# Smaller last routing groups, split slot arithmetic and split first expert loads in a gated cross-attention kernel with a mixture-of-experts tail

## Chip, cores, metric

One core of one Trainium2 chip runs one program. The metric is the device time in microseconds of one launch; the kernel before takes 1301.46 us (median of 3 runs, 1300.9 to 1302.6).

## What is computed

Two layers on 16 batches of 256 tokens, width 256, 16 heads. Layer 0 is cross attention with a mask and a quantised feed-forward block. Layer 1 is cross attention and a mixture of 32 experts, of which each token takes one. The change touches layer 1's second half only:

```python
C = int(math.ceil(CAPACITY_FACTOR * T / E))            # 160 slots for each of 32 experts
logits = xt @ w_router
probs = jax.nn.softmax(logits, axis=-1)
top1 = jnp.argmax(probs, axis=-1)
gate = jnp.take_along_axis(probs, top1[:, None], axis=1)[:, 0]
onehot = jax.nn.one_hot(top1, E, dtype=jnp.int32)
pos = jnp.cumsum(onehot, axis=0)[jnp.arange(T), top1] - 1
accepted = pos < C
slot = jnp.where(accepted, top1 * C + pos, E * C)
buf = jnp.zeros((E * C + 1, H), dtype=x.dtype).at[slot].set(xt)
...
y = jnp.einsum('ecf,efh->ech', jax.nn.silu(g) * u, w_down)
out_tok = y.reshape(E * C, H)[jnp.clip(slot, 0, E * C - 1)]
return (xt + jnp.where(accepted[:, None], out_tok * gate[:, None], 0.0)).reshape(B, S, H)
```

## The kernel before, in words

Each engine has its own program in order, written out by hand, and semaphores tie them. Layer 1 runs over stages `s` of 16 steps `k`, one step for each head. In stage `s` the engines work on the exponentials and the value products of batch `s` (`pe_scores_t` L352, `act_exp` L732, `pe_av` L369), on the scores and row maxima of batch `s + 1` (`pe_scores` L331, `dve_max` L989), and on the tail of batches `s - 1` (heads, output projection, residual, layer norm: `pe_heads`, `pe_out`, `dve_tail_norm` L1068) and `s - 2` (transpose `pe_xm` L442, router `pe_router` L450, logits `act_logits` L804). The maxima of a batch go through GpSimd in two halves (`pool_maxima` L1517), are transposed by TensorE (`pe_maxima` L343), copied by ScalarE and written by a DMA that ScalarE issues (`act_maxima` L747). The second half of batch `s` does this at `k` = 0 (GpSimd) and `k` = 2 (TensorE and ScalarE) of stage `s`, and the transposed scores of heads 8 to 15 of that batch need it.

Routing is done for groups of batches (`GROUPS` L31: four, four, four, three and one). The last batch of a group starts it, in stage `s` = that batch + 2: `dve_route_a` and `act_route` at `k` = 7, `dve_route_b` at 8, `dve_route_hot` at 9 (one-hot rows and their sums `CN`), `pe_ranks` L460 at 13, `dve_route_c` at 14, `dve_route_slots` L1138 at 15. The last writes the slot numbers `SLS`. In the next stage GpSimd issues one indirect DMA for each 128 tokens (`pool_scatter` L1532, `scatters` L1541), which writes their rows, with token number and gate value behind them, to `bufd` in HBM. The rows of a group lie in one of two tiles, `XMS[:, g % 2]`. For the last two groups the scatters stand one behind the other in GpSimd's program: six for the group of three batches, then two.

When all scatters have landed and all `out` rows are written, SyncE issues the rows of the first eight experts (`sp_expert_rows` L1686: for each four experts one `XR` tile with the 32 last slots of each, and one `XE` tile for each expert), all on the semaphore `d_xe[q % 2]`, and then weights 12 to 15. TensorE meanwhile runs a fixed number of spare matmuls that nothing reads (`pe_warm` L596), then takes the experts one by one:

```python
            pe.wait_ge(s_pos, 5)
            pe_warm(5, 58)
            pe_turn(0)
```

`pe_turn` waits for the rows (L605: all five loads of the first four experts) and transposes them; `pe_gate_up`, `pe_expert_down` and `pe_rest_down` are the products; `act_turn`, `act_gate`, `dve_expert` and `dve_expert_out` stand between; GpSimd adds the results to `out` (`pool_expert_out` L1586).

## Time and profile before

| | us |
|---|---|
| median of 3 runs | 1301.46 (1300.9 to 1302.6) |
| the profiled execution, its own time | 1307.5 |
| its span, first to last instruction | 1306.2 |
| TensorE busy in the span | 1222.5 (94%) |
| VectorE, ScalarE, GpSimd busy | 896.4, 709.9, 480.2 |

The profiled execution is 6.0 us longer than the median of the runs, and its span is 1.3 us shorter than its own time. Times in the rows are from the span's start. TensorE takes a float32 matmul in two passes, so a spare matmul of 128 columns counts as two in the trace. The mean granted TensorE clock of the span is 0.984 of full speed. Layer 1's stages end near 1169 us and the experts run from 1184 us to the end.

### The profile page before, as it was taken

The numbers are of one execution on the slowest core, as the hardware profiler recorded it, in microseconds if no ns is written. First come the engines' busy times: TensorE is split into PE (matmuls) and PEld (weight loads), VectorE is DVE, ScalarE is ACT, GpSimd is POOL, SyncE is SP. The second block draws the span as 40 slices with busy tenths as digits, with TensorE's granted clock in tenths as the row PEclk, the third lists the DMA queues.
The fourth block names the chain that finished last, engine by engine and source line by source line (L and its number), as shares of the span: only waits on it lengthen the run. The fifth ranks groups of instructions, "written<-read, shape, count | busy, mean of one in ns | idle before, by whom it ended". The sixth has DMA issues, their size and how long they took to land.

```text
span 1306.2 us, 25224 instructions
## 1 busy us (share of the span) xinstructions
PE 1222.5 (94%) x9297; PEld 861.3 (66%) x9297; DVE 896.4 (69%) x2673; ACT 709.9 (54%) x1194; POOL 480.2 (37%) x675
## 2 busy tenths in 40 slices
PE   6799999999999989999999988999999999889998
PEld 5466666676767654444458765677676776478987
DVE  2687667886687646589999855777868777542333
ACT  1355565555655538889864416566566665522221
POOL 5344334443343100067000433334643643323555
PEclk8899999999999999999999998999999999899999
DMA  5523334233432041000004643355464342137983
GB/s 156 146 71 94 95 96 122 87 89 100 127 91 67 11 130 49 1 1 1 1 1 146 181 126 108 110 153 141 128 174 122 116 138 59 50 136 223 314 202 39
DMA packets 121941, 137.23 MB, mean 105 GB/s; under 512 B 12881, under 2 KB 116427, under 8 KB 121797
## 3 DMA queue, kind: packets, MB, share of 16 engines
q1 hardware_dynamic: 112176, 126.25, 32.7%
q0 software_dynamic: 7296, 8.15, 3.4%
q8 instruction: 74, 1.21, 0.4%
q10 hardware_dynamic: 2346, 1.22, 0.4%
q14 instruction: 49, 0.40, 0.1%
HBM read 58.42 MB, written 27.36 MB: 66 GB/s over the span
## 4 chain that ended last, share of the span: by engine, by line
PE 54%; DVE 6%; issue 4%; ACT 3%; POOL 1%; SPq 1%; ACTq 0%; DMA 0%; POOLq 0%; DVEq 0%
PE PS L576 14%; PE PS L380 5%; PE PS L622 5%; PE PS L363 4%; PE PS L320 4%; PE PS L339 4%; PE PS L590 3%; PE PS L438 2%; PE PS L631 2%; PE PS L412 2%; PE PS L327 2%; PE PS L599 1%; ACT P L737 1%; DVE NM L1001 1%; PE PS L456 1%
## 5 line engine op out<-in xcount | busy, mean ns | idle before, releaser
L737 ACT ACTIVATE P<-PS 128x512 f32<-128x512 f32 x512 | 302.8, 602 | 172.9 <-PE PS L366 100.8
L998 DVE CUSTOM_DVE_ANT_0 MX<-PS,NQ 128x256 bf16<-128x256 f32 x512 | 192.6, 418 | 67.8 <-PE PS L339 67.5
L363 PE MATMUL PS<-QS,KS 99*128 99x256 bf16 x1024 | 227.9, 276 | 8.7 <-ACT P L737 7.6
L1001 DVE TENSOR_REDUCE NM<-PS 128x2 f32<-128x512 f32 x256 | 173.8, 686 | 73.8 <-PE PS L339 70.6
L339 PE MATMUL PS<-KS,QS 96*128 96x256 bf16 x1024 | 199.4, 277 | 24.2 <-DVE NM L998 14.2
L339 PEld LDWEIGHTS PS<-KS,QS 96*128 96x128 bf16 x1024 | 87.3, 98 | 92.2 <-issue 27.8
L380 PE MATMUL PS<-P,V 128*32 128x256 f32 x2048 | 140.6, 393 | 1.5 <-ACT P L737 1.5
L363 PEld LDWEIGHTS PS<-QS,KS 99*128 99x128 bf16 x1024 | 95.4, 99 | 55.7 <-ACT P L737 22.3
L366 PE MATMUL PS<-NK,identb 128*128 128x256 bf16 x512 | 127.9, 274 | 0.0
L576 PE MATMUL PS<-XNT,wup 128*128 128x512 f16 x576 | 124.9, 379 | 0.0
L576 PEld LDWEIGHTS PS<-XNT,wup 128*128 128x128 f16 x576 | 56.2, 98 | 67.4
L380 PEld LDWEIGHTS PS<-P,V 128*32 128x32 f32 x2048 | 54.2, 111 | 51.7 <-issue 27.7
L1590 POOL DMA_INDIRECT out<-YE,IT x40 | 61.6, 1541 | 66.8 <-DVE YE L1410 50.5
L1397 DVE TENSOR_TENSOR HE<-PS,SI 128x320 f32<-128x320 f32 x32 | 15.7, 492 | 80.7 <-PE PS L622 66.2
L783 ACT ACTIVATE V<-PS 128x512 f32<-128x512 f32 x32 | 19.1, 597 | 92.1 <-PE PS L412 78.2
L1524 POOL CAST NP<-NM 128x16 bf16<-128x16 f32 x64 | 17.6, 275 | 132.4 <-DVE NM L998 71.3
L590 PE MATMUL PS<-wdn,G 128*128 128x256 f16 x576 | 65.1, 275 | 0.7 <-DVE G L1307 0.7
L576 PE MATMUL PS<-XNT,wgt 128*128 128x512 f16 x288 | 62.5, 379 | 1.0 <-DVE XNT L1264 1.0
L590 PEld LDWEIGHTS PS<-wdn,G 128*128 128x128 f16 x576 | 56.7, 99 | 8.7 <-DVE G L1307 1.6
L320 PE MATMUL PS<-XNT 128*128 128x256 f32 x256 | 60.7, 380 | 0.4 <-ACT XNT L776 0.4
L1515 POOL TENSOR_TENSOR ST<-ST,mhalf 128x2 f32<-128x2 f32 x32 | 22.4, 700 | 102.6 <-DVE ST L1028 102.4
L366 PEld LDWEIGHTS PS<-NK,identb 128*128 128x128 bf16 x512 | 50.5, 99 | 11.0
(233 smaller groups left out, 2478.5 us busy)
## 6 DMA issues: line engine op xcount, KB each, us to landing
KS<-PP SPq DMA_DIRECT2D x192, 128.0 KB, 3.0
QS<-PP SPq DMA_DIRECT2D x192, 128.0 KB, 2.5
WH<-in_wex SPq DMA_DIRECT2D x16, 768.0 KB
WG<-in_wex SPq DMA_DIRECT2D x10, 768.0 KB
bufd<-bias_row SPq DMA_DIRECT2D x5, 1032.0 KB, 12.2
XE<-bufd SPq DMA_DIRECT2D x32, 129.0 KB
XB<-in_x SPq DMA_DIRECT2D x16, 256.0 KB, 3.0
CT<-in_ctxT SPq DMA_DIRECT2D x16, 256.0 KB, 3.3
```

Source lines behind the costliest of these rows:

```text
L320: ins = tensor.matmul(PS[:, bk, 256 * mt:256 * mt + 256], w[:, k, 128 * mt:128 * mt + 128], src[:, k, :], start=(k == 0), stop=(k == 1))
L339: ins = tensor.matmul(PS[:, bk, 256 * qt:256 * qt + 256], t.QS[b % 3][0:96, h, 128 * qt:128 * qt + 128], t.KS[b % 3][0:96, h, :], start=Tr ...
L363: ins = tensor.matmul(o, t.KS[b % 3][0:99, h, 128 * kt:128 * kt + 128], t.QS[b % 3][0:99, h, :], start=True, stop=(L == 1))
L366: ins = tensor.matmul(o, identb[:, :], t.NK[b % 4][:, kt, :], start=False, stop=True)
L380: ins = tensor.matmul(PS[32 * i:32 * i + 32, ob, 256 * (g % 2):256 * (g % 2) + 256], t.V[b % 3][:, kt, h, :], t.P[h % 8][:, kt, :], start= ...
L576: ins = tensor.matmul(PS[:, 2 * (i % 3) + half, :], w[:, wp, k, 128 * mt:128 * mt + 128], XH[:, k, 1024 * n + 512 * xp:1024 * n + 512 * xp ...
L590: ins = tensor.matmul(PS[:, bk, 256 * tt:256 * tt + 256], GH[:, k, c:c + 128], wdn[:, wp, k, :], start=(j == 0), stop=(j == 17))
L622: ins = tensor.matmul(PS[:, bk, 160 * mt:160 * mt + 160], WG[e % 16][:, i, k, 128 * mt:128 * mt + 128], XET[q % 2][:, k, j, :], start=(k = ...
L737: scalar.activation(t.P[h % 8][:, :, :], PS[:, h % 2, :].rearrange("p (k n) -> p k n", k=2), ACT.Exp).then_inc(s_ex, 1)
L998: ins = vector.tensor_tensor_reduce(t.MX[:, 2 * (h % 2) + qt, :], PS[:, bk, 256 * qt:256 * qt + 256], t.NQ[b % 4][:, qt, :], -1.0, 1.0e30, ...
L1001: ins = vector.tensor_reduce(nm[:, :, h], PS[:, bk, :].rearrange("p (t n) -> p t n", t=2), X, ALU.max, negate=True)
L1590: gpsimd.indirect_dma_start(out=a["out"], out_offset=bass.IndirectOffsetOnAxis(ap=IT[j % 4][:, 0:1], axis=0), in_=YE[j % 4][:, :], in_offs ...
```

## The change

`GROUPS` becomes four, four, four, two, one and one. Groups no longer alternate between the two tiles: `LIES` gives each its tile and its place in it, and `SCATTERED` and `BEFORE` the counts that go with them. The slot arithmetic is cut in two functions, one (`dve_route_rows`) at `k` = 13 ahead of the ranks, with what does not need them, and one with three operations behind them. TensorE's ranks wait for one `CN` less. The scatters of the third group go at other steps. For batch 15 the second half of the maxima moves from step 2 to step 4 on TensorE and ScalarE. ScalarE runs one Silu on a dummy value early. The rows of the first four experts have semaphores of their own, and ScalarE issues two of them; SyncE issues the next five and four weights only when the first two loads have landed. The spare matmuls ahead of the experts go from 58 to 30.

```diff
-GROUPS = [(0, 4), (4, 4), (8, 4), (12, 3), (15, 1)]
+GROUPS = [(0, 4), (4, 4), (8, 4), (12, 2), (14, 1), (15, 1)]
+LIES = {0: (0, 0), 1: (1, 0), 2: (0, 0), 3: (1, 0), 4: (1, 4), 5: (0, 0)}
+SCATTERED = {0: 128, 1: 128, 2: 256, 3: 192, 4: 224, 5: 288}
+BEFORE = {2: SCATTERED[0], 3: SCATTERED[1], 4: SCATTERED[1], 5: SCATTERED[2]}
+def rows_at(L, s):
+    return 4 if (L, s) == (1, NB - 1) else 2
...
+        d_xf = [sem(f"d_xf{i}") for i in range(4)]
+        def own_rows(g):
+            buf, at = LIES[g]
+            return XMS[:, buf, at:at + 2 * GROUPS[g][1], :]
+        def rows_in(j):
+            q, i = divmod(j, 5)
+            if q == 0:
+                return (d_xf[0], 32) if i in (0, 4) else (d_xf[i], 16)
+            return d_xe[q % 2], 80 * (q // 2 + q % 2)
...
-            pe.wait_ge(s_cn, n + 1)
+            pe.wait_ge(s_cn, n)
...
-            if 0 <= s < NB and k == 2:
+            if 0 <= s < NB and k == rows_at(L, s):
                 pe_maxima(L, s, 1)
...
-            pe.wait_ge(s_pos, 5)
-            pe_warm(5, 58)
+            pe.wait_ge(s_pos, 6)
+            pe_warm(5, 30)
...
+            scalar.activation(gates[:, 1:2], gates[:, 0:1], ACT.Silu)
+            act.wait_ge(d_sc[0], SCATTERED[5])
+            act.wait_ge(d_sc[1], SCATTERED[4])
+            act.wait_ge(d_base, 16 * NB)
+            for e in (1, 3):
+                scalar.dma_start(XE[e][:, :], bufd[C * e:C * e + 128, :]).then_inc(d_xf[e], 16)
             act_turn(0)
...
+        def dve_route_rows(g):
+            dve.wait_ge(*dve.last())
             vector.tensor_scalar(sl, rv, -float(C), float(C * E - 1), ALU.mult, ALU.add).then_inc(*dve.tick())
             vector.tensor_scalar(xms[:, :, D + 1], sm, tg[:, 3:4], None, ALU.mult)
             vector.tensor_copy(xms[:, :, D], NUM[:, 2 * b0:2 * b0 + w])
...
         def dve_route_slots(g):
             dve.wait_ge(*dve.last())
-            vector.tensor_scalar(ac, ac, -1.0e6, 1.0e6, ALU.mult, ALU.add).then_inc(*dve.tick())
+            vector.tensor_scalar(ac, ps, float(C), 1.0e6, ALU.is_gt, ALU.mult).then_inc(*dve.tick())
+            vector.tensor_tensor(sl, sl, ps, ALU.add).then_inc(*dve.tick())
             dve.wait_ge(*dve.last())
             vector.tensor_tensor(SLS[:, 2 * b0:2 * b0 + w], sl, ac, ALU.add).then_inc(s_sl, 1)
...
-            dve.wait_ge(d_xe[q % 2], 80 * (q // 2 + 1))
+            dve.wait_ge(*rows_in(j))
...
         def scatters(s, k):
-                at = 16 * (s - (b0 + nb + 1)) + k - (16 if g < 4 else 15)
-                step = 2 if g < 3 else 1
-                if at >= 0 and at % step == 0 and at // step < 2 * nb and g < 4:
-                    found.append((g, at // step))
-                if g == 4 and at == 0:
+                at = 16 * (s - (b0 + nb + 1)) + k - 16
+                when = {0: range(0, 16, 2), 1: range(0, 16, 2), 2: (0, 2, 4, 6, 8, 9, 10, 11)}.get(g, range(2 * nb))
+                if g < len(GROUPS) - 1 and at in when:
+                    found.append((g, when.index(at)))
+                if g == len(GROUPS) - 1 and at == -1:
                     found += [(g, i) for i in range(2 * nb)]
...
-            for e in range(8):
+            for e in (0, 2):
+                sp_expert_rows(e)
+            sp.wait_ge(d_xf[0], 32)
+            for e in range(4, 8):
                 sp_expert_rows(e)
```

The first place is VectorE's program for the last group, from the sums `CN` to the slot numbers `SLS`. Before:

```order
L1127 TENSOR_TENSOR CN<-CN,CS 128x32 [waits s_dve]
L1134 TENSOR_TENSOR OHF<-PS,OHB 128x64 [waits s_rk]
L1136 TENSOR_REDUCE RS<-OHF 128x2 [waits s_pos]
L1143 TENSOR_SCALAR RS<-RS 128x2
L1145 TENSOR_SCALAR RS<-RS 128x2 [waits s_dve]
L1146 TENSOR_TENSOR RS<-RS 128x2
L1148 TENSOR_TENSOR RS<-RS 128x2 [waits s_dve]
L1149 TENSOR_SCALAR XM_122<-RS,tg 128x2
L1151 COPY XM_122<-NUM 128x2
L1153 TENSOR_SCALAR RS<-RS 128x2 [waits s_dve]
L1155 TENSOR_TENSOR SLS<-RS 128x2 [waits s_dve]
```

And now:

```order
L1158 TENSOR_TENSOR CN<-CN,CS 128x32 [waits s_dve]
L1176 TENSOR_SCALAR RS<-RS 128x2
L1177 TENSOR_SCALAR XM_122<-RS,tg 128x2
L1179 COPY XM_122<-NUM 128x2
L1165 TENSOR_TENSOR OHF<-PS,OHB 128x64 [waits s_rk]
L1167 TENSOR_REDUCE RS<-OHF 128x2 [waits s_pos]
L1187 TENSOR_SCALAR RS<-RS 128x2 [waits s_dve]
L1188 TENSOR_TENSOR RS<-RS 128x2
L1190 TENSOR_TENSOR SLS<-RS 128x2 [waits s_dve]
```

Eight operations behind the ranks have become three, and three of the others stand ahead of them.

The second place is GpSimd's program from the middle of stage 14 on (`DMA bufd` is a scatter, `CAST NP` begins the maxima of batch 15's heads 8 to 15, `ST` is the layer norm's power of a batch). Before:

```order
L1537 DMA bufd<-XM_122,SLS 5120x258 x2
L1515 TENSOR_TENSOR ST_124<-ST_124,mhalf 128x2 [waits s_evar]
L1537 DMA bufd<-XM_122,SLS 5120x258 x2
L1524 CAST NP<-NM_115 128x2x8 [waits s_ntr,s_mx]
L1526 TENSOR_TENSOR NR<-NM_115,NP 128x16 [waits s_pool]
L1528 CAST NP<-NR 128x2x8 [waits s_pool]
L1530 TENSOR_TENSOR NP<-NR,NP 128x2x8 [waits s_pool]
L1515 TENSOR_TENSOR ST_124<-ST_124,mhalf 128x2 [waits s_evar] x2
L1537 DMA bufd<-XM_122,SLS 5120x258 [waits s_xm,s_sl]
L1537 DMA bufd<-XM_122,SLS 5120x258 x5
L1537 DMA bufd<-XM_122,SLS 5120x258 [waits s_xm,s_sl]
L1537 DMA bufd<-XM_122,SLS 5120x258
```

And now:

```order
L1574 DMA bufd<-XM_122,SLS 5120x258 x4
L1552 TENSOR_TENSOR ST_124<-ST_124,mhalf 128x2 [waits s_evar]
L1561 CAST NP<-NM_115 128x2x8 [waits s_ntr,s_mx]
L1563 TENSOR_TENSOR NR<-NM_115,NP 128x16 [waits s_pool]
L1565 CAST NP<-NR 128x2x8 [waits s_pool]
L1567 TENSOR_TENSOR NP<-NR,NP 128x2x8 [waits s_pool]
L1552 TENSOR_TENSOR ST_124<-ST_124,mhalf 128x2 [waits s_evar]
L1574 DMA bufd<-XM_122,SLS 5120x258 [waits s_xm,s_sl]
L1574 DMA bufd<-XM_122,SLS 5120x258 x3
L1552 TENSOR_TENSOR ST_124<-ST_124,mhalf 128x2 [waits s_evar]
L1574 DMA bufd<-XM_122,SLS 5120x258 [waits s_xm,s_sl]
L1574 DMA bufd<-XM_122,SLS 5120x258
```

Behind these twelve stands one more pair of scatters, the last group's. Two scatters no longer stand between `ST` and the maxima, four of the last eight now stand ahead of the last `ST`, and only two wait for the last group.

The third place is where the first experts' rows are issued. SyncE before:

```order
L1694 DMA XR_142<-bufd 128x1x258 [waits d_base,d_sc1,d_sc0]
L1697 DMA XE_134<-bufd 128x258
L1697 DMA XE_135<-bufd 128x258
L1697 DMA XE_136<-bufd 128x258
L1697 DMA XE_137<-bufd 128x258
L1694 DMA XR_143<-bufd 128x1x258
L1697 DMA XE_138<-bufd 128x258
```

And now:

```order
L1732 DMA XR_142<-bufd 128x1x258 [waits d_base,d_sc1,d_sc0]
L1735 DMA XE_134<-bufd 128x258
L1735 DMA XE_136<-bufd 128x258
L1732 DMA XR_143<-bufd 128x1x258 [waits d_xf0]
L1735 DMA XE_138<-bufd 128x258
```

The loads of experts 1 and 3 (`XE_135`, `XE_137`) have left SyncE's program, for ScalarE's ahead of its first `XET` copy, and the next five wait.

## Rows read from the trace of the kernel before

**Rows 1.** The page: its first line and the engines' busy times

```profile
span 1306.2 us, 25224 instructions
PE 1222.5 (94%) x9297; PEld 861.3 (66%) x9297; DVE 896.4 (69%) x2673; ACT 709.9 (54%) x1194; POOL 480.2 (37%) x675
```

**Rows 2.** Chain that ended last, from routing to experts: start us, us, what

```profile
1169.48 6.63 PE PS L599 x57
...
1178.09 6.40 PE PS L599 x55
1184.50 0.23 PE PS L607 x2
```

**Rows 3.** Stretches: busy time of each engine (instructions), TensorE's granted clock, DMA share, GB/s

```profile
1008.00:1012.00 4.00, 2.63 (x27) 1.69 (x29) 3.90 (x10) 1.97 (x4) 0.56 (x2) 1.00 0.01 3
1132.00:1136.00 4.00, 2.52 (x28) 1.11 (x25) 3.39 (x8) 2.68 (x5) 3.21 (x5) 1.00 0.09 32
1136.00:1140.00 4.00, 3.13 (x20) 1.82 (x24) 0.00 (x0) 2.06 (x5) 0.48 (x3) 0.62 0.29 101
1180.00:1184.00 4.00, 4.00 (x39) 4.00 (x37) 0.00 (x0) 0.00 (x0) 0.00 (x0) 1.00 0.87 241
1185.00:1306.20 121.20, 114.88 (x844) 103.38 (x844) 43.97 (x152) 29.48 (x73) 61.65 (x40) 0.99 0.74 198
```

**Rows 4.** Timeline, last group's slots: start us, us, instruction, [idle before <-releaser]

```profile
1168.58 0.19 DVE L1127 TENSOR_TENSOR CN<-CN,CS 128x32 bf16<-128x32 bf16 x1
1169.20 0.23 DVE L1134 TENSOR_TENSOR OHF<-PS,OHB 128x64 f32<-128x64 f32 x1 [0.43 <-issue]
1169.46 0.22 DVE L1136 TENSOR_REDUCE RS<-OHF 128x2 f32<-128x64 f32 x1
1170.72 0.16 DVE L1155 TENSOR_TENSOR SLS<-RS 128x2 int32<-128x2 f32 x1
```

**Rows 5.** Timeline, first and last of the eight slot operations, group of three

```profile
1164.65 0.17 DVE L1143 TENSOR_SCALAR RS<-RS 128x6 f32<-128x6 f32 x1
...
1165.61 0.17 DVE L1155 TENSOR_TENSOR SLS<-RS 128x6 int32<-128x6 f32 x1
```

**Rows 6.** Timeline of GpSimd, first and last of the last eight scatters

```profile
1166.56 1.05 POOL L1537 DMA_INDIRECT bufd<-XM,SLS  x1 [3.92 <-DVE SLS L1155]
...
1175.59 0.97 POOL L1537 DMA_INDIRECT bufd<-XM,SLS  x1 [0.30 <-issue]
```

**Rows 7.** Timeline of SyncE's issues ahead of the experts

```profile
1164.76 0.40 SPq L1672 DMA_DIRECT2D out<-XNT  x1
1178.00 0.66 SPq L1694 DMA_DIRECT2D XR<-bufd  x1
1178.71 1.86 SPq L1697 DMA_DIRECT2D XE<-bufd  x4
```

**Rows 8.** DMA issues of 128 KB by line: count, KB each, median us to landing

```profile
KS<-PP SPq DMA_DIRECT2D x192, 128.0 KB, 3.0
QS<-PP SPq DMA_DIRECT2D x192, 128.0 KB, 2.5
```

**Rows 9.** Timeline, second half of batch 15's maxima

```profile
1134.31 0.67 DVE L1001 TENSOR_REDUCE NM<-PS 128x2 f32<-128x512 f32 x1
1135.56 0.21 POOL L1524 CAST NP<-NM 128x16 bf16<-128x16 f32 x1
1136.77 0.27 PE L348 MATMUL PS<-identb,NP 128*24 128x128 bf16 x2 [1.84 <-POOL NP L1530]
```

**Rows 10.** Timeline, ScalarE routing the group of three; the first Silu's table load

```profile
1155.61 0.22 ACT L808 ACTIVATE LG<-PS 128x64 f32<-128x64 f32 x1 [2.14 <-PE PS L456]
1156.72 0.36 ACT L814 ACTIVATE EX<-OHF 128x192 f32<-128x192 f32 x1 [0.89 <-DVE OHF L1106]
...
1186.34 1.28 ACT L937 ACT_TABLE_LOAD   x1
1188.13 2.34 PE L622 MATMUL PS<-XET,WG 128*128 128x160 f32 x16
```

More of the change, by code:

```diff
@@ L446, in pe_xm @@
             g, at, _ = GROUP_OF[b]
-            src = XM0 if L == 0 else XMS[:, g % 2, 2 * at:2 * at + 2, 0:D]
+            src = XM0 if L == 0 else own_rows(g)[:, 2 * at:2 * at + 2, 0:D]
             pe_transpose4(src, bk).then_inc(s_xmp, 1)
@@ L828, in act_slot @@
                 act_exp(L, s, k)
-            if 0 <= s < NB and k == 2:
+            if 0 <= s < NB and k == rows_at(L, s):
                 act_maxima(L, s, 1)
@@ L1071, in dve_tail_norm @@
             g, at, _ = GROUP_OF[b]
-            st, out = (STE0, XM0[:, :, :]) if L == 0 else (STE1, XMS[:, g % 2, 2 * at:2 * at + 2, 0:D])
+            st, out = (STE0, XM0[:, :, :]) if L == 0 else (STE1, own_rows(g)[:, 2 * at:2 * at + 2, 0:D])
             if k == 11:
@@ L1136, in dve_route_c @@
             vector.tensor_reduce(ps, ohf, X, ALU.add).then_inc(*dve.tick())
+        def dve_route_rows(g):
+            b0, nb = GROUPS[g]
+            w = 2 * nb
+            sm, rv, sl = RS[:, 1, 0:w], RS[:, 2, 0:w], RS[:, 4, 0:w]
+            xms = own_rows(g)
+            dve.wait_ge(*dve.last())
+            vector.tensor_scalar(sl, rv, -float(C), float(C * E - 1), ALU.mult, ALU.add).then_inc(*dve.tick())
+            vector.tensor_scalar(xms[:, :, D + 1], sm, tg[:, 3:4], None, ALU.mult)
+            dve.wait_ge(s_num, 1)
+            vector.tensor_copy(xms[:, :, D], NUM[:, 2 * b0:2 * b0 + w])
         def dve_route_slots(g):
@@ L1140, in dve_route_slots @@
             w = 2 * nb
-            sm, rv, ps, sl, ac = (RS[:, i, 0:w] for i in range(1, 6))
-            xms = XMS[:, g % 2, 0:w, :]
-            vector.tensor_scalar(sl, rv, -float(C), float(C * E - 1), ALU.mult, ALU.add).then_inc(*dve.tick())
+            ps, sl, ac = (RS[:, i, 0:w] for i in range(3, 6))
             dve.wait_ge(*dve.last())
-            vector.tensor_scalar(ac, ps, float(C), None, ALU.is_le).then_inc(*dve.tick())
+            vector.tensor_scalar(ac, ps, float(C), 1.0e6, ALU.is_gt, ALU.mult).then_inc(*dve.tick())
             vector.tensor_tensor(sl, sl, ps, ALU.add).then_inc(*dve.tick())
-            dve.wait_ge(*dve.last())
-            vector.tensor_tensor(sl, sl, ac, ALU.mult).then_inc(*dve.tick())
-            vector.tensor_scalar(xms[:, :, D + 1], sm, tg[:, 3:4], None, ALU.mult)
-            dve.wait_ge(s_num, 1)
-            vector.tensor_copy(xms[:, :, D], NUM[:, 2 * b0:2 * b0 + w])
-            dve.wait_ge(*dve.last())
-            vector.tensor_scalar(ac, ac, -1.0e6, 1.0e6, ALU.mult, ALU.add).then_inc(*dve.tick())
             dve.wait_ge(*dve.last())
@@ L1221, in dve_slot @@
                         dve_route_hot(GROUP_OF[s - 2][0])
+                    if k == 13:
+                        dve_route_rows(GROUP_OF[s - 2][0])
                     if k == 14:
```

21 lines of the change are left out of this document (10 added, 11 removed).

## The prediction

> **What bounds the kernel now.** I read the page first: TensorE is busy for 94% of the span, no other engine for more than 69% [rows 1]. So time can only be won where TensorE waits or runs work that nothing needs. The stretches say where that is. From 1185 us to the end TensorE is busy for 114.88 of 121.20 us at a granted clock of 0.99, with the DMA engines at 0.74 [rows 3]: the experts are bound by TensorE, and they move as one block with the moment at which the first of them starts. The chain of waits then shows what sets this moment: from 1169.48 us it runs through the spare matmuls of `pe_warm`, 57 passes, some more, and 55 passes to 1184.49 us (58 matmuls are 116 passes), and the first expert's rows are taken at 1184.50 us [rows 2]. That is a fixed cover of 15.0 us over something else: the last group's slots, its scatters, and the landing of rows. I went through that path in the timeline.
>
> The last group's one-hot ranks are multiplied at 1169.20 us, the slot numbers are done at 1170.88 us [rows 4]. GpSimd is not ready for them: it began the six scatters of the group of three batches at 1166.56 us, and the last of the eight ends at 1176.56 us, one every 1.29 us (9.03 us between the first and the last start, over 7) [rows 6]. SyncE issues the first rows at 1178.00 us, 1.44 us later; the last `out` write was issued at 1164.76 us, 13 us before, so the scatters are what it waits for [rows 7]. The fourth `XE` load starts near 1180.1 us (1178.71 and three times 1.86 / 4). Loads of this size land 2.5 to 3.0 us after their issue starts [rows 8]. So the five loads that TensorE waits for are there at 1182.6 to 1183.1 us, and the spare matmuls, not the rows, end last, by some 1.5 us.
>
> **The change, part by part.** All times are sums within the profiled execution (span 1306.2 us, own time 1307.5 us); the median of the runs is 1301.46 us, 6.0 us less than that own time, and I take the difference over unchanged.
>
> *Groups of two, one, one.* Behind the last slot numbers only two scatters are left. The hand-over from slot numbers to the first scatter took 0.78 us in the group of three (1165.78 to 1166.56) [rows 5, 6]. From the last slot numbers to the end of the last scatter: 0.78 + 1.29 + 0.97 = 3.04 us, against 1176.56 - 1170.88 = 5.68 us now. Gain **2.64 us**. The two scatters of batch 14 have slot numbers by about 1165.3 us, are out of GpSimd by 1168.6 us, and are no obstacle. The four of the group of two go in stage 16, where GpSimd waits anyway.
>
> *Shorter slot arithmetic.* From the end of the reduce (1169.68 us) to the slot numbers (1170.88 us) it is 1.20 us for eight operations [rows 4]; in the group of three the eight took 1.13 us, 0.14 us each [rows 5]. Three are left, 0.45 us with the one wait: gain **0.75 us**. The three moved ahead cost 0.42 us behind `CN`, which ends at 1168.77 us, and so end at 1169.19 us, when the ranks were multiplied before: the earlier ranks (without the wait for `CN`) win nothing that I count. Bounds: 0.4 lost if they cost more, 0.1 gained.
>
> *The first rows.* TensorE's first expert now waits for `XR` and one `XE` only. SyncE issues `XR` 1.44 us after the last scatter, `XE` 0.71 us later [rows 7], and that lands 2.5 to 3.0 us after its issue; I take 2.75, the middle of the two rows. Sum 4.9 us behind the last scatter, against 1184.49 - 1176.56 = 7.93 us now: gain **3.03 us** (2.8 to 3.3). The cover: 30 spare matmuls are 60 passes of 0.116 us (6.63 / 57) [rows 2], 7.0 us, from about 1169.4 to 1176.4 us. By the terms so far the slot numbers are done at 1170.13 us, the last scatter ends at 1173.2 us and the rows land at 1178.1 us, so TensorE is bare for some 1.7 us, and it is the rows that end last. Rows 4 to 7, SyncE's other five loads and the four weights are held until then; they are first needed four and twelve experts later, at 3.2 us or more an expert, so I cost it at nothing. If that cover went, it would be the rows of expert 4 that are late.
>
> *Table load.* The load of Silu's table took 1.28 us at 1186.34 us, inside the first expert [rows 10]. TensorE took no harm: it was in the second expert's products from 1188.13 to 1190.47 us, and only then needs the first one's. Its early place lies in a wait of ScalarE. Zero.
>
> *Stages 14 and 15.* Two scatters stood in front of the maxima's first cast (1135.56 us), whose last input was there at 1134.98 us; TensorE then waited 1.84 us for them, with the scores of heads 3 and 4 queued behind [rows 9]. Now the scatters are done before and these scores stand ahead of the wait: up to 1.84 us saved. Two things give back: the group of two now routes in stage 15, between exponentials, where ScalarE waits for VectorE (0.89 us in the group of three [rows 10]), and its ranks take some 0.3 us of TensorE. I take the difference, **0.7 us**; bounds -0.5 (the wait is hidden otherwise) and 2.2 (with the clock, below).
>
> *Three full groups.* Each sheds two of eight slot operations, 0.28 us, in stages in which VectorE is busy for 3.90 of 4 us and TensorE for 2.63 [rows 3]: at most 0.84 us together. VectorE is not last all the time; I take half, **0.4 us** (0 to 0.84).
>
> Sum: 2.64 + 0.75 + 3.03 + 0.7 + 0.4 = 7.5 us. The median goes from 1301.46 to **1294.0 us**; the span of a profile like this one from 1306.2 to 1298.7 us.
>
> **The rivals.** *First: the clock falls as the spare matmuls are cut.* TensorE was busy for 2.52 of 4 us from 1132 us, with the wait of 1.84 us in it, and the next 4 us were granted 0.62, a mixture of its two levels of 2.4 and 1.2 GHz [rows 3]: a loss of 0.38 x 4 = 1.5 us. The bare time ahead of the first expert is nearly as long. Against it: 2.63 of 4 us at 1008 us was followed by nothing of the kind (1.00) [rows 3], and here 7 us without a gap come first. It would give 1294.0 + 1.5 = 1295.5 us. The Trainium skill, page "TensorE: Matmul & The Clock Gate", section "HAM oscillation — how this bites in real kernels", says that a wait for a DMA between bursts of matmuls can let the clock gate fall back to the half rate, so that the next burst starts slow. By that rule this change pays at the very place where it saves; the two rows of this trace point to different sides. Chance 0.20.
>
> *Second: the rows land later, since four loads are under way at once.* Two engines now issue together, and 0.53 MB moves before all four have landed instead of 0.26 MB for the first two. In the stretch from 1180 to 1184 us, which held such loads, 241 GB/s were moved [rows 3]; the 0.27 MB more take 1.1 us. It would give 1295.1 us. The Trainium skill, "DMA: Bandwidth & Descriptors", section "Issuing engines are not separate DMA queues", says that transfers of all issuing engines interleave on the same 16 DMA engines and that a second issuer saves issue time only. By that rule ScalarE's loads stretch the two that TensorE waits for. Chance 0.15.
>
> *Third: stage 15 keeps nothing*, because exponentials wait for routing: 0.7 and 0.4 are lost and 0.5 is paid: 1295.6 us. For it speaks the 0.89 us in rows 10; against it, that TensorE has value products to run at that step. Chance 0.10. *Its mirror:* the gap goes and the slow stretch behind it too, 1.5 us more: 1292.5 us, chance 0.07.
>
> *Fourth, slower than before: the clock falls at the first expert and stays down.* At the lower level TensorE does half its work, so 15 us at it eat the whole gain, and every further microsecond costs 0.5; 24 us would give 1294.0 + 12 = 1306.0 us. The experts are TensorE without a break [rows 3], which speaks against it. Chance 0.02. *No effect:* if what SyncE waits for were the `out` write, the shorter scatters would win nothing; 13 us against landings of 3 exclude it nearly [rows 7, 8]. With several of the mishaps above together the gain could fall under 2.6 us: 0.03 for both.
>
> **How the numbers follow.** The forecast has 0.43; with the cases at 1295.1 to 1295.6 and at 1292.5 it makes 0.95, all of them faster by over 2.6 us. A difference of 0.2% (2.6 us) is about what a measurement of this kernel can tell from none. The range reaches up to the two likeliest mishaps together with nothing from stage 15 (1294.0 + 1.5 + 1.1 + 0.7 = 1297.3) and down to the forecast with the upper bounds of stage 15 and of the full groups (1294.0 - 1.5 - 0.4 = 1292.1): 1292.0 to 1297.3 us. Faster 0.95, same 0.03, slower 0.02.
>
> **What would show it.** After the last group's slot numbers, two scatters, 3.0 us in all; three operations between reduce and slot numbers in 0.45 us; the chain of waits with a DMA or SyncE's queue, not a spare matmul, ahead of the first expert; TensorE bare there for 1 to 2 us; the first expert 7.5 us earlier, near 1177 us; the stretch from there to the end still 121 to 122 us long. A granted clock under 1.00 in the first 4 us of experts shows the first rival, a landing over 3.3 us after `XE`'s issue the second. The forecast is wrong if the first expert starts after 1180 us, or if the experts' stretch grows by over 1 us.

## The result, and the profile after

The changed kernel takes 1298.6 us (median of 12 runs, 1297.1 to 1302.0) against 1301.9 us of the kernel before beside it (12 runs, 1300.2 to 1308.6): the ratio is 0.9972, 95% interval 0.9960 to 0.9984. It is faster, by 3.3 us on the medians. Predicted were 7.5 us, and the range (1292.0 to 1297.3 us) does not hold it.

The page of the changed kernel, to set beside [rows 1]:

```profile
span 1297.4 us, 25132 instructions
PE 1215.1 (94%) x9242; PEld 856.7 (66%) x9242; DVE 895.4 (69%) x2680; ACT 710.4 (55%) x1196; POOL 481.3 (37%) x675
```

TensorE is busy for 7.4 us less, 6.5 of it by 28 spare matmuls fewer (56 passes of 0.116 us, [rows 2]), and its share is the same. Where it waits now is read from the chain that ended last, against [rows 2] (start us, us, what):

```profile
1157.65 3.94 PE PS L623 x20
...
1163.43 0.97 POOL bufd L1574
1164.40 0.30 issue
1164.71 3.63 DMA bufd<-XM,SLS
1168.36 0.66 SPq L1732
1169.02 0.05 issue
1169.07 4.45 DMA XE<-bufd
...
1173.57 0.69 PE PS L631 x2
...
1175.85 3.36 PE PS L646 x16
```

The chain has the form that I forecast: two scatters, SyncE's queue, a DMA, the first expert. It is the durations in it that are new. The scatter that starts at 1164.71 us is followed by SyncE 3.65 us later, where [rows 6, 7] had 2.41; the row load lands after 4.45 us, where I took 2.75; and the matmuls at either end run slowly: the 20 passes of line 623 in 3.94 us, where 0.116 us a pass makes 2.3, and the 16 products of line 646 in 3.36, where the chain has 2.18 for the same 16 one expert later.

The stretches say why (columns as in [rows 3]; TensorE's granted clock is the third number from the right):

```profile
1112.00:1156.00 44.00, 38.75 (x356) 27.06 (x354) 27.10 (x86) 23.36 (x48) 15.09 (x22) 1.00 0.32 115
1156.00:1160.00 4.00, 3.40 (x20) 3.43 (x21) 1.83 (x12) 2.08 (x4) 2.02 (x2) 0.71 0.43 162
1160.00:1164.00 4.00, 3.68 (x31) 3.55 (x30) 1.49 (x10) 0.35 (x2) 0.57 (x1) 0.87 0.08 28
1168.00:1172.00 4.00, 0.96 (x9) 0.77 (x7) 0.00 (x0) 0.00 (x0) 0.00 (x0) 0.91 0.55 139
1172.00:1176.00 4.00, 1.96 (x8) 1.56 (x9) 0.00 (x0) 0.89 (x3) 0.00 (x0) 0.50 0.28 56
1176.00:1180.00 4.00, 4.00 (x24) 4.00 (x23) 0.49 (x1) 1.09 (x3) 0.00 (x0) 0.73 0.97 313
1174.29:1297.37 123.08, 116.71 (x846) 104.81 (x844) 43.84 (x152) 28.59 (x72) 61.69 (x40) 0.97 0.74 199
```

The clock is whole through stages 14 and 15, where the kernel before had 0.62 [rows 3]. It is down to its lower level (1.2 of 2.4 GHz) for a while around the last batch's logits, and again from about 1171.5 us, after TensorE had been bare since 1168.95 us, until about 1178 us. The last group's slots, against [rows 4]:

```profile
1161.72 0.24 DVE OHF L1165
...
1161.98 0.23 DVE RS L1167
...
1162.23 0.17 DVE RS L1187
1162.40 0.07 DVE RS L1188
...
1162.49 0.17 DVE SLS L1190
```

From the end of the reduce to the slot numbers it is 0.45 us, as forecast.

**A second look at the kernel before.** Its profiled execution had taken 1307.5 us, 6 us over its median, so a difference between the two traces is not yet the change. Two more executions of it were profiled, `before_again` and `before_third`.

> The kernel before, unchanged, for a second profiled execution. If the clock of stages 14 and 15 falls to half twice again (windows 1124 to 1128 and 1136 to 1140 us at about 0.6) it belongs to the kernel; if it stays at 1.00 there, the 5.4 us between the two traces are a matter of one execution. The slow stretch at 745 to 750 us, 3.1 us long, should be gone if it was chance.

It took 1304.1 us. The slow stretch at 745 to 750 us was gone, and the clock fell again in stage 15, once, for 6.8 us.

> The kernel before again, for a third profiled execution: the first two were 5.9 and 2.5 us above its median. Theory (the clock falls in stages 14 and 15 in each execution, once or twice, 6.8 us in all): from the copy of batch 12's transposes to the end 209.8 to 211.0 us, as in the first two. Rival (in the common execution, near 1301.5 us, it does not fall there, which is why the medians are 3.3 us apart and the profiled executions 8.9): 206 us or less.

It took 1300.0 us. From batch 12's copy to the end it is 207.0 us, 1 us over the rival's figure, but its reason holds: in all this time, until the last 2 us, the clock does not fall (ScalarE's copies of the normed batches 12 to 16, counted from 1, so that the program's batch 15 is the 16th, as the measure of the stages, and the last scatter and SyncE's first issues of this trace):

```profile
1091.68 0.63 ACT L802 ACTIVATE XMT<-PS 128x512 f32<-128x512 f32 x1
1113.80 0.62 ACT L802 ACTIVATE XMT<-PS 128x512 f32<-128x512 f32 x1
1133.07 0.62 ACT L802 ACTIVATE XMT<-PS 128x512 f32<-128x512 f32 x1
1145.57 0.60 ACT L802 ACTIVATE XMT<-PS 128x512 f32<-128x512 f32 x1
1156.92 0.60 ACT L802 ACTIVATE XMT<-PS 128x512 f32<-128x512 f32 x1 [6.66 <-PE PS L327]
```
```profile
1168.29 0.97 POOL L1537 DMA_INDIRECT bufd<-XM,SLS  x1 [0.30 <-issue]
```
```profile
1170.71 0.66 SPq L1694 DMA_DIRECT2D XR<-bufd  x1
1171.42 1.86 SPq L1697 DMA_DIRECT2D XE<-bufd  x4
```

The same copies in the changed kernel:

```profile
1092.33 0.63 ACT L826 ACTIVATE XMT<-PS 128x512 f32<-128x512 f32 x1
1113.74 0.62 ACT L826 ACTIVATE XMT<-PS 128x512 f32<-128x512 f32 x1
1131.40 0.60 ACT L826 ACTIVATE XMT<-PS 128x512 f32<-128x512 f32 x1 [0.81 <-PE PS L351]
1144.52 0.60 ACT L826 ACTIVATE XMT<-PS 128x512 f32<-128x512 f32 x1
1155.86 0.60 ACT L826 ACTIVATE XMT<-PS 128x512 f32<-128x512 f32 x1 [6.97 <-PE PS L351]
```

The gaps between these starts repeat between traces to 0.02 us where the clock does not fall, so differences between them price an edit far better than the medians do. The five stretches of the tail, in us (before: `before_third`), with what the prediction made of each:

| stretch | before | after | gain | forecast |
|---|---|---|---|---|
| copy of batch 12 to copy of the last | 65.24 | 63.53 | 1.71 | 1.1 |
| last logits to the last scatter's start | 9.48 | 6.96 | 2.52 | 3.39 |
| last scatter's start to the first row issue | 2.42 | 3.65 | -1.23 | 0 |
| first row issue to the first expert's copy | 6.52 | 5.93 | 0.59 | 3.03 |
| first expert's copy to the end | 121.48 | 123.08 | -1.60 | 0 |
| sum | | | 1.99 | 7.5 |

(From the last copy to the last logits it is 1.89 us in both.) Against the forecast the two landings between the last scatter and the first expert lack 3.67 us, the clock behind it 1.60 and the way to the last scatter 0.87; stages 14 and 15 give 0.61 more. The first two profiled executions of the kernel before spent 68.99 and 67.73 us in the first row's stretch, 3.75 and 2.49 us more than the third, for their clock falls. The changed kernel had none there. That it loses some of these in its mean is the likely rest of the 3.3 us of the medians; how many of the executions of the kernel before fall there was not counted.

### The profile page after: what moved, and what is told of

Same layout as the page of the kernel before. It is cut to its first block, busy times and chain, and to the rows that moved or that the text cites. A ratio compares the mean times of both kernels' runs of the same rounds, so it can differ in the third digit from the quotient of the medians.

```text
span 1297.4 us, 25132 instructions
## 1 busy us (share of the span) xinstructions
PE 1215.1 (94%) x9242; PEld 856.7 (66%) x9242; DVE 895.4 (69%) x2680; ACT 710.4 (55%) x1196; POOL 481.3 (37%) x675
## 4 chain that ended last, share of the span: by engine, by line
PE 53%; DVE 6%; issue 4%; ACT 2%; POOL 2%; DMA 1%; SPq 1%; ACTq 0%; POOLq 0%; DVEq 0%
PE PS L600 14%; PE PS L646 5%; PE PS L404 5%; PE PS L387 4%; PE PS L344 4%; PE PS L363 4%; PE PS L614 3%; PE PS L462 2%; PE PS L655 2%; PE PS L436 2%; PE PS L351 2%; DVE NM L1033 1%; ACT P L761 1%; PE PS L480 1%; PE PS L445 1%
```

## The experiments

The kernel before ran at 1301.2 to 1301.6 us beside all of them. A ratio is against it; it is taken within each series, and differs from the quotient of the two medians by up to 0.15%, so kernels are compared by their ratios. "Behind the logits" is behind the start of the last `LG` copy.

**Stages 14 and 15.** `stage_only` is the kernel before with

```diff
-            if 0 <= s < NB and k == 2:
+            if 0 <= s < NB and k == (4 if (L, s) == (1, NB - 1) else 2):
...
+                if g == 2:
+                    if at in (0, 2, 4, 6, 8, 9, 10, 11):
+                        found.append((g, (0, 2, 4, 6, 8, 9, 10, 11).index(at)))
```

> The kernel before with the maxima of the last batch two k later on TensorE and ScalarE, and the third group's scatters at 0, 2, 4, 6, 8, 9, 10, 11; nothing else of the change. Theory (stages 14 and 15 carry the change's whole gain): the clock stays at 1.00 from 1112 to 1156 us, the norm of the last batch ends 5.4 us earlier than in the kernel before, and the run is 3 to 5 us faster than the kernel before, as fast as the whole change or faster. Rival (my forecast's term): 0.7 us faster. Rival (the clock of stages 14 and 15 fell in the profiled execution of the kernel before by chance, since that execution was 5.6 us longer than its median): no difference of over 0.5 us in the medians.

1300.4 us (12 runs), ratio 0.9988 (0.9973 to 1.0004): by the runs alone not told from no gain. Copy of batch 12 to the last: 63.58 us against 65.24, nearly all of it in one gap, batch 13 to 14, of 17.66 instead of 19.27 us. So the edit is worth 1.66 us in an execution without falls, not 5.4, which was what two disturbed executions seemed to say; and the forecast's 0.7 was too small. `stage_undone` is the changed kernel with the two edits put back:

> The changed kernel with the maxima of the last batch and the third group's scatters put back where the kernel before had them. Theory: the clock falls twice between 1120 and 1156 us again, and what is left (groups of two, one, one, the shorter arithmetic, the first rows) is worth 0.5 us or nothing: within 1 us of the kernel before, so 3 to 5 us slower than the changed kernel. Rival (stages 14 and 15 are chance of one profiled execution): as fast as the changed kernel, within 0.5 us.

1302.3 us (12 runs, 1297.6 to 1307.9), ratio 0.9998 (0.9983 to 1.0013). The median agrees with the theory, the trace only half: the clock fell once in stage 15, for 3.4 us, and the tail from batch 12's copy was 205.2 us, as long as the changed kernel's 205.0. Its runs spread over 10 us, as those of no other kernel here but `together17`; why, no trace tells. Its trace holds the price of the clock at the last ranks, below. `maxima_back` tells which of the two edits it is (it has the wide spare matmuls told below as well; this is the rest of its edit):

```diff
-    return 4 if (L, s) == (1, NB - 1) else 2
+    return 2
```

> The changed kernel with 12 spare matmuls of 512 columns, and the last batch's maxima back at k = 2; the third group's scatters keep their new steps. Theory (the scatters in GpSimd's queue are what made the maxima wait, and the move of the maxima by itself gives TensorE something to do meanwhile; each is worth about half): the wait of TensorE for GpSimd's NP is about 1.2 us against 1.84 before and 0.60 now, and from the 13th to the 14th batch's copy 18.5 us against 19.27 and 17.66. Rival (the scatters' steps alone do it): 17.7 us. Rival (the maxima alone do it): 19.3 us. The clock falls either in stages 14 or 15 or at the last logits, not in both.

1298.7 us (9 runs), ratio 0.9966 (0.9951 to 0.9982). The gap was 19.11 us: the second rival, the maxima's place makes 1.45 us of the 1.61 and the scatters' steps 0.16. (The clock fell 1 us before the gap's end, which can lengthen it by 0.5 us at most, so by the gap alone the maxima's place makes 0.95 to 1.45.) TensorE's wait, ahead of that fall, says the same: 1.08 us of its 1.24 come from the maxima's place. First in the changed kernel and then in this one, against 1.84 us in [rows 9]:

```profile
1129.85 0.27 PE L372 MATMUL PS<-identb,NP 128*24 128x128 bf16 x2 [0.60 <-POOL NP L1567]
```
```profile
1133.57 0.27 PE L372 MATMUL PS<-identb,NP 128*24 128x128 bf16 x2 [1.68 <-POOL NP L1568]
```

**The groups, and the slot arithmetic.** `groups_back` is the changed kernel with `GROUPS` as before (and its tables), and 50 spare matmuls as in `spare50`, with which it is compared.

> The changed kernel with 50 spare matmuls and the groups as before, three batches and one. Theory (the groups' term of my forecast holds): the last scatter starts 2.6 us later behind the last logits (9.6 instead of 6.95 us, or 8.5 if the clock does not fall at the ranks), because six scatters of the group of three stand ahead of the last two again, and the first expert starts as much later. Rival (two late lone scatters pay in the landing what they save in the queue, since the instruction fetch meets them): the landing is 2.4 us again instead of 3.5, so only 1.6 us of the 2.6 show at the first issue.

1296.9 us (10 runs), ratio 0.9966 (0.9951 to 0.9981), against 1297.9 us. The last scatter starts 8.78 us behind the logits instead of 6.95, the landing takes 2.42 us instead of 3.47, and between batches 14 and 16 the single batches cost 0.39 us (24.46 against 24.07). From batch 12's copy to the end: 203.16 against 202.88 us. Of 1.83 us at the last scatter's start the landing takes back 1.05 and the single batches 0.39. The largest term of the change that I had right by its mechanism, 2.64 us, is worth 0.3 us where it stands; the two kernels' ratios, 0.9966 and 0.9962, do not differ either. `slots_undone` puts the eight operations back (with wide spare matmuls):

> The changed kernel with 12 spare matmuls of 512 columns and the slot arithmetic as before. Theory: from the reduction of OHF to the last operation's end 1.20 us instead of 0.45 (my forecast's term), and the last scatter 0.75 us later behind the last logits, 7.7 us. Rival (GpSimd is late by itself, its queue waits 0.5 us between the slots and the first scatter): less than 0.4 us later.

Its reduce and its slot numbers:

```profile
1162.58 0.22 DVE L1168 TENSOR_REDUCE RS<-OHF 128x2 f32<-128x64 f32 x1
...
1163.65 0.16 DVE L1191 TENSOR_TENSOR SLS<-RS 128x2 int32<-128x2 f32 x1
```

1.01 us from the end of the one to the end of the other, where the kernel before took 1.20 and, in `before_third`, 1.19; no run shows why it is shorter here. Measured from `OHF`'s start, since the clock fell earlier in this execution, the last scatter comes 3.55 us behind it and 2.99 with the three operations: 0.56 us for the term of 0.75. The gap from batch 12 to 13 was 22.11 us, against 21.42 in every kernel with the short arithmetic and all full groups: 0.7 us for the term "three full groups" of 0.4. All of it comes from the third of these groups: the stages in which the first two route are as long before as after, to 0.01 us. Of the 0.7, 0.28 us come back between batches 15 and 16 (11.07 to 11.35).

**The clock ahead of the first expert.** `spare50`:

```diff
-            pe_warm(5, 30)
+            pe_warm(5, 50)
```

> The changed kernel with 50 spare matmuls ahead of the first expert instead of 30. Theory (the clock is what the cut of the spare matmuls costs): TensorE is bare for less than 1 us ahead of the first expert's transposes, the granted clock stays at 1.00 there, the first expert starts where it did (its rows' landing sets it, 4.45 us behind the issue), and the experts' stretch falls from 123.8 to about 121.9 us: about 2 us faster than the changed kernel, 1296.5 us on its median. Rival (the 20 more matmuls, 46.7 us of columns a thousand, end behind the landing): 50 matmuls last about 11.6 us from 1162 us and end near 1173.5, as the rows land; then the gain is under 1 us. Rival (the clock falls for another reason, the work at half speed ahead of the ranks): no difference at all.

1297.9 us (9 runs, 1293.4 to 1299.2), ratio 0.9962 (0.9949 to 0.9976). First expert's copy to the end: 121.49 us, against 123.08 with 30. In this trace the clock is whole from 1164 us through the first experts. In ten other kernels of this study, all with more spare work than the changed one, the stretch took 121.5 us (122.3 in `rows_alone`, whose second expert starts late). By these traces the cut to 30 costs 1.6 us, the sum of the first rival; the two ratios, whose intervals overlap, say 0.1%, or 1.3 us.

**The last ranks.** In all 13 profiled executions with the maxima moved, the clock fell for 3.4 us or more beginning between 1.0 us before and 1.5 us behind the last logits; in the five with the maxima at k = 2 it did not, but four of these fell in stage 14 or 15. What it costs is seen in the 10 spare matmuls ahead of the ranks, here in `stage_undone`, where the clock was whole, and then with it down, in `warm17`:

```profile
1161.89 2.48 PE L623 MATMUL PS<-ident,ones 128*128 128x128 f32 x20
```
```profile
1159.50 4.11 PE L623 MATMUL PS<-ident,ones 128*128 128x128 f32 x20
```

The ranks stand behind them, and the last scatter started 5.83 us behind the logits in `stage_undone` and 6.96 in the changed kernel: 1.13 us, lost at a place where the kernel before lost nothing, since its queue of eight scatters was the longer wait: in `stage_only` these 10 took 4.11 us too, and the last scatter still came 9.46 us behind the logits. `warm17` tries to keep the clock:

```diff
-                        pe_warm(5, 14)
+                        pe_warm(5, 17)
```

> The changed kernel with 12 spare matmuls of 512 columns ahead of the first expert, and 17 spare matmuls instead of 14 ahead of the last batch's transposes. Theory (the clock falls at the last logits because TensorE is bare for 0.9 us and twice 0.78 us there, where the kernel before had 0.27 us and twice 0.78): the first of these is down to 0.2 us, the clock stays at 1.00, the last scatter starts 5.8 us behind the last logits instead of 6.95, and the first expert is reached by the landing of the rows or by the 12 spare matmuls, 14.4 us behind the logits instead of 15.5. Rival (the fall is decided earlier, in stage 15, where the moved maxima leave TensorE thinner): the clock falls at the same place, 6.95 us.

1296.4 us (5 runs), ratio 0.9947 (0.9926 to 0.9968). TensorE was bare for 0.24 us there, and the clock fell all the same; the last scatter came at 6.97 us. In `stage_only` it had been bare for 0.27 us, as in the kernel before, and the clock fell too. This bare stretch is not the reason; what is stays open. `ranks_free` takes the 10 away instead:

```diff
-                    if s - 2 == NB - 1:
-                        pe_warm(5, 10)
-            pe_warm(5, 30)
+            pe_warm(5, 60)
```

> The changed kernel without the 10 spare matmuls ahead of the last batch's ranks, and 60 ahead of the first expert. Theory (in the changed kernel the clock falls at these 10 and they end 1.5 us behind the row that the ranks wait for): the last scatter starts 1.5 us earlier behind the last logits (6.95 us to 5.5 us) where the clock has fallen, and the last scatter's packets are through before the instruction fetch of 16 KB that ran beside them, so its landing takes 2.4 us instead of 3.3 to 3.6. Together 2.4 us earlier at the first issue. Rival (the ranks wait for VectorE's row anyway, as in the kernel before, where TensorE was bare for 0.6 us there): no gain at the scatters, a fall of the clock more at the experts. Rival for the landing: it stays 3.3 to 3.6 us with the fetch elsewhere.

1299.6 us (10 runs), ratio 0.9991 (0.9982 to 1.0001). Both parts of the theory come near, 5.82 us to the last scatter (5.5 expected) and 2.42 us to the issue, and yet nothing is gained over the changed kernel's 0.9972: with the clock down for 6.8 us, 60 spare matmuls end 18.7 us behind the logits, 5 us after the rows. A cover sized at the upper level is a wait at the lower.

**The last scatter's landing.** The DMA view of 1165 to 1168 us in the changed kernel (packets, MB, share; and the issue's landing):

```profile
q0 software_dynamic: 92, 0.18, 18.0%
q8 instruction: 1, 0.02, 2.6%
...
bufd<-XM,SLS POOLq DMA_INDIRECT x1, 3.6
```

One packet of instructions (16 KB, in the trace from 1165.90 us, 1.26 us long) moves among the last scatter's, and two of that scatter's packets follow it until 1167.82 us, where the others had ended at 1166.73. The trace has 73 such packets for 18,484 matmuls and weight loads, one for some 250, so they are taken here for TensorE's instructions. In the eleven traces with 30 or more spare matmuls of 128 columns and the clock up, three of them of the kernel before, this one starts 3.6 to 4.0 us behind the first of them. In the kernel before that was 2.2 us before the last scatter's start; with two scatters it meets the last one. `wide_spare` moves it:

```diff
-            pe_warm(5, 30)
+            for _ in range(12):
+                tensor.matmul(PS[:, 5, 0:512].rearrange("p (a n) -> p a n", n=128), ones[:, :], bc(ident[:, :], 1, 4), start=True, stop=True)
+            pe_warm(5, 2)
```

> The changed kernel with 12 spare matmuls of 512 columns and 2 of 128 in place of the 30 of 128: as much work for TensorE as 50, with a quarter of the instructions. Theory (TensorE's instruction fetch, one packet of 16 KB and about 1.1 us on one DMA engine, starts 3.9 us behind the first of these spare matmuls in every trace, and with the change that is when the last scatter's packets move: the packets of that engine wait behind it): the fetch moves behind the first experts' start, the last scatter lands 2.4 us behind its start as in the kernel before instead of 3.3 to 3.6, and the rows are issued 1 us earlier. Rival (two scatters alone land later than eight in a row for another reason, such as the descriptors' start): the landing stays at 3.3 to 3.6 us with no fetch beside it.

1294.55 us (4 runs, 1294.4 to 1296.5), ratio 0.9958 (0.9941 to 0.9974). The same view around its last scatters, 1163.3 to 1166.3 us, has no instruction packet, and SyncE issued 2.40 us behind the last scatter's start (1163.04 to 1165.44):

```profile
q0 software_dynamic: 96, 0.19, 18.5%
```

So 0.9 to 1.3 us of the last scatter's landing is the fetch. Over all traces, the landing is 2.40 to 2.42 us in the twelve where no fetch meets the last scatter, and 3.3 to 3.7 us in the six where one does.

**The rows.** `rows_before` restores the five loads on one semaphore, with 58 spare matmuls:

> The changed kernel with the first experts' rows as before: five loads from SyncE on one semaphore, none from ScalarE, nothing held back, 58 spare matmuls. Theory (the rows one by one save the four issues, and little else, since the landing of the changed kernel takes 4.2 to 4.5 us and not the 2.75 us that I took): the rows land 6.3 us behind the first issue as in the kernel before, against 4.9 to 5.2 us now, so the first expert starts 1.1 to 1.4 us later than in the kernel with 50 spare matmuls and the clock stays up; the medians differ by about 1.2 us. Rival (my forecast's term): 3.0 us. Rival (the four loads at once cost what the issues save): 0, within 0.3 us.

1298.6 us (10 runs), ratio 0.9973 (0.9958 to 0.9987), against 0.9962 of `spare50`; the intervals overlap. The first copy comes 7.41 us behind the first issue against 5.54, but half of the difference is the cover: by the trace the five rows have landed 5.95 us behind the first issue, 1.2 us before the last spare matmul ends. In `spare50` the two are there after 5.02 us. The early loads are worth 0.9 us. `rows_alone` keeps the second, third and fourth expert's loads back:

```diff
+            act.wait_ge(d_xf[0], 32)
             for e in (1, 3):
...
-            for e in (0, 2):
-                sp_expert_rows(e)
+            sp_expert_rows(0)
...
             sp.wait_ge(d_xf[0], 32)
+            sp_expert_rows(2)
```

> The changed kernel with 50 spare matmuls, the loads of experts 1, 2 and 3 held back until the first expert's two have landed. Theory (the landing's length is its own, 4.2 us, whatever is under way beside it): SyncE's wait for the two ends 5.0 us behind the first issue as with four under way. Rival (four at once share the DMA engines; my second rival): it ends at 3.5 to 4.0 us. In both the second expert starts late, so the time is no guide.

SyncE's queue (the line joins two `XE` issues, of which the second, expert 2's, stands behind the wait), and the landing that ends the wait, from the chain that ended last:

```profile
1170.87 0.66 SPq L1733 DMA_DIRECT2D XR<-bufd  x1
1171.58 4.11 SPq L1736 DMA_DIRECT2D XE<-bufd  x2
1175.73 0.57 SPq L1733 DMA_DIRECT2D XR<-bufd  x1
```
```profile
1171.58 3.77 DMA XE<-bufd
```

SyncE goes on at 1175.37 us, 4.50 us behind the first issue, against 5.03 in `spare50`, 5.18 in the changed kernel and 4.88 to 5.19 in all kernels with four loads under way in this order: two loads fewer gain 0.4 to 0.7 us, between the theory and the rival. My second rival's mechanism is there, at about half its price of 1.1 us. With `XR` alone beside it the load still lands after 3.77 us, not 2.75. `rows_order` lets both begin at once:

```diff
+            scalar.dma_start(XR[0][:, :], bufd.rearrange("(e c) d -> e c d", c=C)[0:4, 128:160, :]).then_inc(d_xf[0], 16)
             for e in (1, 3):
-            if j == 0:
+            if j == 0 and q:
```

> The changed kernel with 50 spare matmuls, and the loads in another order: ScalarE issues the four experts' rest (XR) first and then experts 1 and 3, SyncE experts 0 and 2, so the two loads for which the first expert waits are the first of two queues. Theory (the landing is long because what the first expert needs is issued 0.7 us late and shares the DMA engines with loads that nobody waits for yet): both have landed 3.5 us behind the first issue instead of 5.0; the 50 spare matmuls then end last (11.4 us), and the first expert starts no earlier than in the kernel with 50, the SyncE queue's own wait ends 1.5 us earlier. Rival (a landing takes its 4.2 us whatever is under way beside it): SyncE's wait ends 0.7 us earlier or less.

1297.2 us (10 runs), ratio 0.9974 (0.9964 to 0.9983). SyncE's wait ended 4.61 us behind the issue: 0.4 to 0.6 us of the 0.7, the rival. (With the same order it ended after 4.60 us in `together17`, but after 5.14 in `together`, so the gain is not steady.) The Trainium skill, "DMA: Bandwidth & Descriptors", section "Issuing engines are not separate DMA queues", says that a second issuing engine saves issue time and nothing else; this pair of runs agrees, as no more than the 0.71 us of `XR`'s issue is gained.

The trace also tells which load is the long one. `XE` of expert 0, first in SyncE's queue, had landed 2.00 us behind its issue; `XR`, first in ScalarE's, after 4.59 us. In `together` it is 2.16 and 5.13 us, and there the chain that ended last has `XR`; in the changed kernel the two `XE` that ScalarE issues land so (shortest, median, longest):

```profile
1167.26 5.12 DMA XR<-bufd
```
```profile
DMA to landing us min/median/max: 2.1/3.3/4.6
```

So an `XE` load out of `bufd` lands after 1.9 to 2.3 us where it is the first of its queue (twelve traces). `XR`, of the same 129 KB, takes 4.6 to 5.1 us, and the `XE` loads issued beside and behind it land only after 4.3 to 4.7 us. What sets `XR` apart is its shape: four pieces of 32 rows, one of each expert, where an `XE` is 128 rows in a piece. The semaphore gets one report at once and four late ones for an `XR`, and sixteen for an `XE`, as if four DMA engines moved the one and sixteen the other. That is an inference; no run gives `XR` another shape.

**Together.** Three of these edits at once, 9 wide spare matmuls:

> The changed kernel with three edits together: no spare matmuls ahead of the last batch's ranks, the spare matmuls ahead of the first expert 9 of 512 columns, and the four experts' rest (XR) loaded by ScalarE first while SyncE loads expert 0. Theory (each removes one of three waits that the traces showed: 1.1 us at the ranks, 1.0 us at the last scatter's landing, 0.5 us at the rows): last scatter 5.8 us behind the last logits, its landing 2.4, first expert 5.1 to 5.3 us behind the issue: 13.4 us from the last logits to the first expert's copy, against 15.5 with the wide spare matmuls alone; 1293 us on the median. Rival (the clock falls again at the experts, since TensorE's spare work ends 1 to 2 us early): the experts' stretch grows from 121.5 to 123 us and the kernel is as fast as the one with the wide spare matmuls alone, 1294.5.

1295.3 us (6 runs, 1293.3 to 1296.4), ratio 0.9940 (0.9919 to 0.9962): faster than the kernel before, and, as far as ratios of two series can tell (0.9960 to 0.9984 for the changed one), than the changed one. Two of the three waits went (5.83 us to the last scatter, 2.41 to the issue); the third did not, as `XR` took 5.1 us. The first copy comes 13.89 us behind the logits, the shortest here, although the clock was down for 6.8 us from the logits on. `together17` adds three spare matmuls ahead of the last transposes and one wide one:

> The kernel with all edits together, with 17 spare matmuls instead of 14 ahead of the last transposes and 10 of 512 columns instead of 9 ahead of the first expert. Theory: if the clock stays up at the ranks, the first expert's copy comes 13.3 to 13.9 us behind the last logits and the experts' stretch takes 121.5 us: 1293 to 1294.5 us, the fastest. Rival (without the spare matmuls at the ranks TensorE is bare for 1.5 us more there, and the clock falls all the same, for 6.8 us): as together, 1295 us.

1295.3 us (12 runs, 1293.8 to 1307.5), ratio 0.9951 (0.9931 to 0.9971), the clock down for 6.8 us as well: nothing more. Between these two and `wide_spare` the runs do not decide.

## Why the prediction was wrong

**The first rows** (3.03 us forecast). This is the step that failed: the landing of 2.75 us, and the reading that the spare matmuls, not the rows, end last. From the last scatter's end to the first expert I had 1.44 + 0.71 + 2.75 = 4.9 us; it was 2.67 + 0.71 + 4.45 = 7.8 us, as long as the 7.9 before. The 2.75 was taken from the landings of other loads of 128 KB [rows 8]. For an `XE` by itself it is not too short (1.9 to 2.3 us), but I left out `XR`, which is issued first, takes 4.6 to 5.1 us, and holds up what is issued with it; the four loads at once add 0.4 to 0.7 us. Why `XR` is slow is an inference from its shape.

By the same number I read that in the kernel before the rows are there 1.5 us ahead of the last spare matmul. In the profiled execution they had landed at 1184.00 us, 6.00 us behind the first issue and 0.5 us before the spare matmuls ended. And that cover of 15.0 us belonged to one execution: 116 passes of 0.116 us are 13.5 us, and that execution's chain has three gaps in it, of 1.2 us together:

```profile
1176.11 0.52 issue
...
1177.14 0.25 issue
...
1177.65 0.44 issue
```

In `before_again` and `before_third` it took 13.22 us without a gap, and the rows came last, by 1.6 and 1.3 us. The chain of the latter runs through them:

```profile
1172.85 3.87 DMA XE<-bufd
```

So the cut of the spare matmuls could gain nothing by itself: the wait under them was as long as they or longer. The 1.44 had been a scatter's landing that no fetch met. What is left of the term is 0.9 us, and the fetch eats it.

**Groups of two, one, one, and the arithmetic** (2.64 and 0.75). The mechanism and the sum were right where the clock is whole: 3.65 us in `stage_undone` against 3.39. In the changed kernel 1.13 us of it are lost, since the last ranks, which nobody waited for, now set the end, and the clock is down there. The arithmetic by itself gave 0.56.

**The clock** (first rival, chance 0.20). It came true with its price, 1.6 us for 1.5, and at the spot named. That the sizes agree is in part luck: TensorE was bare for 4.6 us and not for 1.7, because the scatter's landing was 1.2 us longer and the rows' 1.7, and the clock was down for 6.8 us, where the price was taken from a fall of 3.4 us. The Trainium skill, "TensorE: Matmul & The Clock Gate", section "HAM oscillation — how this bites in real kernels", says that a wait for a DMA can let the gate fall so that the next burst of matmuls starts slow; this trace agrees, with granted clocks of 0.50 and 0.73 behind the bare stretch, and `spare50` takes it away by filling the wait.

**Stages 14 and 15, and the full groups** (0.7 and 0.4). Together 1.7 us for 1.1. The maxima's move alone makes 0.95 to 1.45 of the 1.84 us that [rows 9] offered. I had taken off 0.89 us for the routing in stage 15 and 0.3 for its ranks; the single batches cost 0.39 in all. So the third rival, that stage 15 keeps nothing, did not come. The mirror rival (the slow stretch goes too) shows in the first two traces of the kernel before, and not in the third.

**The table load and the held back loads** (0): nothing in the traces speaks against either.

**Four loads at once** (second rival, 0.15): it named the right place, and the mechanism is there, at 0.4 to 0.7 us and not 1.1; the larger part of the longer landing is `XR`'s own.

**Slower** (the fourth rival): the clock came back within 7 us. The stretch grew by 1.6 us, one of the two signs by which the forecast was to be wrong.

## What to carry to other kernels

A fixed cover of spare work hides how long the thing under it takes: before a cover is cut, find that time in a trace (the landing of each load by its own shape, not by another load of the same size), or raise and lower the cover once. When a queue in front of a wait is shortened, the next things in line come out: here an instruction fetch, and spare matmuls that run slowly at a fallen clock; behind eight scatters neither cost anything. And where executions of one kernel differ by more than the edit is worth, compare stretches between fixed events of several traces, not one trace with one trace.

## What the hardware showed that I had not expected

- One instruction fetch for TensorE, a single packet of 16 KB that takes 0.9 to 1.9 us, holds back packets of other transfers: 3.3 to 3.7 us instead of 2.4 for a scatter's landing. Fewer, wider spare matmuls move it: one comes for some 250 matmuls and weight loads, whatever their work.
- Two loads of 129 KB from the same tensor: `XE`, 128 rows in one piece, lands after 1.9 to 2.3 us; `XR`, four pieces of 32 rows, after 4.6 to 5.1 us, and an `XE` issued behind it after 4.3 to 4.7.
- The clock's falls move with the schedule: with the last maxima moved, they left stages 14 and 15 and came to the last logits in 13 of 13 traces. Covering the longest bare stretch ahead of it did not stop them.
